# Deeper rings and earlier cuts for the pairs of a message pass that runs inside an attention phase

### What is the reference?

```python
xn = layernorm(x)                                          # (2500, 512)
# message pass: a product with each of 16 relation weights, then rows picked and summed by node
h_self = xn @ W_self.T + b_self
H_all = einsum('rod,nd->rno', W_rel, xn) + b_rel[:, None, :]
agg = segment_sum(H_all[rel, tails], heads) + segment_sum(H_all[rel + 8, heads], tails)
gnn = relu(h_self + agg)
# linear attention, 8 heads of 64
y = layernorm(xn) * ln_gamma + ln_beta
q, k, v = y @ qkv_w.T + qkv_b                              # q and k: elu(.) + 1
kv, k_sum = einsum('bhnd,bhne->bhde', k, v), sum(k)
mix = ((q @ kv) / (q . k_sum + 1e-8)) @ out_w.T + out_b + xn
x = x + gnn + mix
# then a mixture of 8 experts (2 for each row) on layernorm(x), added to x
```

### Which lines change?

176 pairs instead of 186 run in the first phase, and 196 in the attention phase, spread over its steps 0 to 40. There the ring of gathered rows has 7 places instead of 4 (`raw`, and `low` for the low words), and high words and one-hots have 4 instead of 2 (`high`, `hot`); the new places lie in tiles that are free by then, and `ring`, `cuts` and `left` count the places and what must have left them. ScalarE and VectorE handle a pair two places of the step ahead of TensorE (`pair_after`), and VectorE adds the pair of two before ahead of a pair's one-hots and low words, not behind them. The biases of keys, queries and output are no longer added by VectorE: TensorE starts each of those products with one matmul of a 2-row bias (high and low word) against ones, and ScalarE reads keys and queries from PSUM. Attention operations sit at other places within their step, and the input of a step's tile is loaded and normalised a step earlier. Not in the diff below: the loads of the small beta weights go one 128x512 block at a time, two a step, instead of four blocks every other step; the expert weights' third load comes later; the places of the attention's results (`zmix`) and the semaphores of the later gathers follow the new layout.

```diff
@@ -26,6 +26,10 @@
 NP = 2 * SH
+SA = SH - 10
+GA, GB = 4, 7
+STEPS = 44
+PSTEPS = 41
 NX = 8
@@ -52,12 +56,34 @@
+def ring(st):
+    if st < SA:
+        return st % GA, st // GA, st - GA if st >= GA else None
+    n, g = st - SA, (st - SA) % GB
+    before = len(range(g, SA, GA)) if g < GA else 0
+    return g, before + n // GB, st - GB if n >= GB else SA - 1 - (SA - 1 - g) % GA if g < GA else None
+TURNS = [sum(ring(st)[0] == g for st in range(NP)) for g in range(GB)]
+def cuts(st):
+    return st % 2 if st < SA else (st - SA) % 4
+def left(st):
+    return max(st - 1, 0) if st < SA + 2 else SA + max(st - SA - 3, 0)
 def pairs_of_tile(q, i):
...
     n, first, last = NT * (q - QS - 1) + i, 3, NT * R
-    at = [SH * max(0, t - first) // (last - first) for t in (n, n + 1)]
+    at = [SA * max(0, t - first) // (last - first) for t in (n, n + 1)]
     return range(*at)
@@ -71,14 +97,19 @@
-    first, steps = 2, 44
-    if it < first or s % 2 == 0 and s:
+    if not 0 <= it < PSTEPS:
         return None
-    a, b = (SH * (t - first) // (steps - first) for t in (it, it + 1))
-    n = b - a
-    at = (1, 3, 5, 7, 0)[:n]
-    order = sorted(at)
-    return SH + a + order.index(s) if s in order else None
+    a, b = ((NP - SA) * t // PSTEPS for t in (it, it + 1))
+    places = sorted((1, 3, 5, 7, 0, 4)[:b - a])
+    return SA + a + places.index(s) if s in places else None
+def pair_after(it, s):
+    return pair_of_step(it + (s + 2) // 8, (s + 2) % 8)
+FIRST = [pair_of_step(0, s) for s in range(2) if pair_of_step(0, s) is not None]
...
@@ -219,19 +252,27 @@
-        def even(st):
-            return G[:, 2 * (st % 4), :]
-        def odd(st):
-            return G[:, 2 * (st % 4) + 1, :]
-        def both(T, st):
-            return T[:, 2 * (st % 4):2 * (st % 4) + 2, :]
+        def raw(st):
+            g = 2 * ring(st)[0]
+            return G[:, g:g + 2, :] if g < 2 * GA else xb[:, 16 + g:18 + g, :] if g < 12 else xb[:, 20:24:2, :]
+        def low(st):
+            g = 2 * ring(st)[0]
+            xl = xTl[:, :].rearrange("p (a d) -> p a d", d=D)
+            return Gr[:, g:g + 2, :] if g < 2 * GA else xl[:, g - 4:g - 2, :] if g < 12 else xl[:, 0:4:2, :]
+        def high(st):
+            c = cuts(st)
+            return spp[:, c] if c < 2 else xTh[:, (12 + 2 * c) * D:(14 + 2 * c) * D].rearrange("p (a d) -> p a d", a=2)
+        def hot(st):
+            c = cuts(st)
+            return ohr[:, c] if c < 2 else xTl[:, 3 * D + (c - 2) * 2 * P:3 * D + (c - 1) * 2 * P].rearrange("p (a d) -> p a d", a=2)
...
         def pair_bank(st):
-            return psb[6 + st % 2 if st < SH else st % 2]
+            return psb[6 + st % 2 if st < SA else st % 2]
...
@@ -490,11 +543,16 @@
                     pool.wait_ge(S("tb_ok"), 1)
-                wait(pool, "st_pe", st - 3)
-                for t, landed, to in ((2 * st, f"g_even{st % 4}", even(st)), (2 * st + 1, f"g_odd{st % 4}", odd(st))):
+                g, _, gone = ring(st)
+                if gone is not None:
+                    pool.wait_ge(S("st_pe"), gone + 1)
+                elif st >= SA:
+                    pool.wait_ge(S("rg_pe"), 1)
+                for j in range(2):
+                    t, landed = 2 * st + j, row_sem(j, g)
                     pool.indirect_dma_start(
-                        out=to, out_offset=None, in_=hh_d if st < SH else ht_d,
-                        in_offset=bass.IndirectOffsetOnAxis(ap=tbl[:, t, 0:1], axis=0)).then_inc(S(landed), 16)
+                        out=raw(st)[:, j, :], out_offset=None, in_=hh_d if st < SH else ht_d,
+                        in_offset=bass.IndirectOffsetOnAxis(ap=tbl[:, t, 0:1], axis=0)).then_inc(landed, 16)
...
@@ -530,10 +588,13 @@
                     act.wait_ge(S("tb_ok"), 1)
-                act.wait_ge(S(f"g_even{st % 4}"), 16 * (st // 4 + 1))
-                wait(act, "st_pe", st - 1)
-                act.wait_ge(S(f"g_odd{st % 4}"), 16 * (st // 4 + 1))
-                act.activation(spp[:, st % 2], both(G, st), ACT.Copy).then_inc(S("st_hi"), 1)
+                g, turn, _ = ring(st)
+                act.wait_ge(row_sem(0, g), 16 * (turn + 1))
+                wait(act, "st_pe", left(st))
+                if st == SA + 2:
+                    act.wait_ge(S("h_pe"), NT * NQ)
+                act.wait_ge(row_sem(1, g), 16 * (turn + 1))
+                act.activation(high(st), raw(st), ACT.Copy).then_inc(S("st_hi"), 1)
@@ -593,38 +654,42 @@
                 for s in range(8):
-                    if s == 1 and A is not None:
-                        z_part(A)
-                    if s == 3 and V is not None:
+                    st = pair_after(it, s)
+                    if st is not None:
+                        hi_pair(st)
+                    if s == 1 and V is not None:
                         o_hi(V)
-                    if s == 5 and V is not None:
-                        y_res(V)
-                    if s == 6 and B is not None:
-                        act.wait_ge(S("m_k2"), B + 1)
-                        act.activation(kE, kb, ACT.Exp, bias=vbias[:, B:B + 1])
-                        act.activation(kR, kb, ACT.Relu, bias=vbias[:, B:B + 1]).then_inc(S("m_e"), 1)
-                    if s == 6 and Q is not None:
-                        act.wait_ge(S("m_k2"), NT + Q + 1)
-                        act.activation(kE, kb, ACT.Exp)
-                        act.activation(kR, kb, ACT.Relu).then_inc(S("m_e"), 1)
-                    if s == 7 and A is not None:
-                        xm_part(A)
-                    if s == 7 and U is not None:
+                    if s == 3 and B is not None:
+                        act.wait_ge(S("m_k"), B + 1)
+                        wait(act, "m_k3", B)
+                        act.activation(kE, psb[2][:], ACT.Exp, bias=vbias[:, B:B + 1])
+                        act.activation(kR, psb[2][:], ACT.Relu, bias=vbias[:, B:B + 1]).then_inc(S("m_e"), 1)
+                    if s == 3 and Q is not None:
+                        act.wait_ge(S("m_k"), NT + Q + 1)
+                        act.wait_ge(S("m_k3"), NT + Q)
+                        act.activation(kE, psb[2][:], ACT.Exp)
+                        act.activation(kR, psb[2][:], ACT.Relu).then_inc(S("m_e"), 1)
+                    if s == 5 and B is not None:
+                        act.wait_ge(S("m_p1"), B + 1)
+                        wait(act, "m_kv", B)
+                        act.activation(vt, psb[3][:], ACT.Copy).then_inc(S("m_v"), 1)
+                    if s == 5 and U is not None:
                         act.wait_ge(S("q_tr"), U + 1)
...
                         act.activation(qT, psb[7][:], ACT.Copy).then_inc(S("q_t"), 1)
-                    if s == 7 and B is not None:
-                        act.wait_ge(S("m_p1"), B + 1)
-                        wait(act, "m_kv", B)
-                        act.activation(vt, psb[3][:], ACT.Copy).then_inc(S("m_v"), 1)
-                    st = pair_of_step(it, s)
-                    if st is not None:
-                        hi_pair(st)
+                    if s == 5 and A is not None:
+                        xm_part(A)
+                    if s == 6 and V is not None:
+                        y_res(V)
+                    if s == 7 and it < 2 * NT:
+                        z_part(it)
...
             act.wait_ge(S("nb2"), 1)
+            for st in FIRST:
+                hi_pair(st)
             for it in range(STEPS):
@@ -680,9 +745,9 @@
         def _(pe):
-            def three(ps, lh, ll, rh, rl):
+            def three(ps, lh, ll, rh, rl, first=True):
                 for k in range(KC):
-                    a = pe.matmul(ps, lh(k), rh(k), start=k == 0, stop=False)
+                    a = pe.matmul(ps, lh(k), rh(k), start=first and k == 0, stop=False)
                     a = pe.matmul(ps, lh(k), rl(k), start=False, stop=False)
@@ -712,8 +777,8 @@
                 for j in range(2):
-                    pe.matmul(ps, ohr[:, st % 2, j, :], spp[:, st % 2, j, :], start=j == 0, stop=False)
-                    a = pe.matmul(ps, ohr[:, st % 2, j, :], Gr[:, 2 * (st % 4) + j, :], start=False, stop=j == 1)
+                    pe.matmul(ps, hot(st)[:, j, :], high(st)[:, j, :], start=j == 0, stop=False)
+                    a = pe.matmul(ps, hot(st)[:, j, :], low(st)[:, j, :], start=False, stop=j == 1)
                 a.then_inc(S("st_pe"), 1)
@@ -736,9 +801,12 @@
-            def proj(ps, s, q, name):
+            def proj(ps, s, q, name, bias=None):
+                if bias is not None:
+                    pe.matmul(ps, onr, HSr[0:2, bias, :], start=True, stop=False)
                 three(ps, lambda k: mxh(s)[:, k * P:(k + 1) * P], lambda k: mxl(s)[:, k * P:(k + 1) * P],
-                      lambda k: hi_of(q, k), lambda k: lo_of(q, k)).then_inc(S(name), 1)
+                      lambda k: hi_of(q, k), lambda k: lo_of(q, k),
+                      first=bias is None).then_inc(S(name), 1)
...
@@ -770,15 +838,17 @@
```

(146 more changed lines are left out.)

1 line of the change is left out of this document (removed).

### What does the profiler show before the change?

The page is one execution under the profiler, slowest core; times in us unless marked ns, Lnnn a source line. Parts: engine busy times, 40 slices in busy tenths (PEclk is TensorE's granted clock), DMA queues, the critical chain, the costliest instruction groups (busy, mean ns, idle before and its releaser), DMA issues. The chain is left out here.

```text
span 2341.8 us, 29861 instructions
## 1 busy us (share of the span) xinstructions
PE 2084.8 (89%) x9564; PEld 1620.7 (69%) x9564; DVE 1812.3 (77%) x3623; ACT 733.5 (31%) x1022; POOL 1328.0 (57%) x1198
## 2 busy tenths in 40 slices
PE   5999899999999999999998888887688888558995
PEld 4878777777787887878876566666566766456871
DVE  5698988998888888888887576676688888784446
ACT  4100000000023333333332454555466655441110
POOL 1007777777367777777775465576566656103225
PEclk9999999999999999999999799998799999778995
DMA  5533322222067878877878565555565556434547
GB/s 202 177 113 114 113 91 78 90 88 73 21 208 246 247 235 247 248 243 238 249 243 208 179 208 168 172 171 149 157 185 172 179 179 157 140 126 140 165 142 243
DMA packets 175698, 398.54 MB, mean 170 GB/s; under 512 B 35368, under 2 KB 35752, under 8 KB 175544
## 3 DMA queue, kind: packets, MB, share of 16 engines
q0 software_dynamic: 77216, 218.64, 33.4%
q1 hardware_dynamic: 98328, 177.99, 21.6%
HBM read 283.99 MB, written 112.53 MB: 169 GB/s over the span
## 5 line engine op out<-in xcount | busy, mean ns | idle before, releaser
L685 PE MATMUL ps<-Wh,xTh 128*128 128x512 f32 x1600 | 649.1, 406 | 21.5 <-DVE Wl L289 9.8
L687 PE MATMUL ps<-Wh,xTl 128*128 128x512 f32 x1600 | 631.3, 395 | 0.0
L686 PE MATMUL ps<-Wl,xTh 128*128 128x512 f32 x1600 | 631.3, 395 | 0.0
L495 POOL DMA_INDIRECT G<-h_tails,tbl x372 | 431.9, 1161 | 298.4 <-PE ps L716 204.8
L536 ACT ACTIVATE spp<-G 128x1024 fp32r<-128x1024 f32 x372 | 391.9, 1057 | 656.4 <-PE ps L716 305.5
L495 POOL DMA_INDIRECT G<-h_heads,tbl x372 | 458.5, 1233 | 194.6 <-issue 122.2
L1075 DVE TENSOR_TENSOR Gr<-G,spp 128x1024 fp32r<-128x1024 f32 x372 | 454.4, 1222 | 141.0 <-ACT spp L536 140.6
L475 POOL DMA_INDIRECT table_scratch<-msg x333 | 332.3, 998 | 220.6 <-DVE msg L1005 119.3
L715 PE MATMUL ps<-spp,ohr 128*128 128x512 f32 x744 | 313.0, 421 | 123.1 <-DVE acc L1081 121.4
L685 PEld LDWEIGHTS ps<-Wh,xTh 128*128 128x128 f32 x1600 | 305.2, 191 | 93.0 <-DVE Wl L289 10.7
L687 PEld LDWEIGHTS ps<-Wh,xTl 128*128 128x128 f32 x1600 | 304.3, 190 | 67.3
(11 more groups left out here) (263 smaller groups left out, 2423.4 us busy)
## 6 DMA issues: line engine op xcount, KB each, us to landing
h_heads<-HS SPq DMA_DIRECT2D x160, 256.0 KB, 2.0
h_tails<-HS SPq DMA_DIRECT2D x160, 256.0 KB, 3.7
Wraw<-in_w_all SPq DMA_DIRECT2D x84, 256.0 KB, 3.8
xb<-xn_scratch SPq DMA_DIRECT2D x60, 256.0 KB, 3.6
h_heads<-Wraw SPq DMA_DIRECT2D x47, 256.0 KB, 2.0
xb<-in_betw SPq DMA_DIRECT2D x8, 1024.0 KB, 7.2
G<-h_heads,tbl POOLq DMA_INDIRECT x372, 4.6
G<-h_tails,tbl POOLq DMA_INDIRECT x372, 3.9
```

Source lines behind the costliest of these rows:

```text
L495: pool.indirect_dma_start(out=to, out_offset=None, in_=hh_d if st < SH else ht_d, in_offset=bass.IndirectOffsetOnAxis(ap=tbl[:, t, 0:1], a ...
L685: a = pe.matmul(ps, lh(k), rh(k), start=k == 0, stop=False)
L686: a = pe.matmul(ps, lh(k), rl(k), start=False, stop=False)
L687: a = pe.matmul(ps, ll(k), rh(k), start=False, stop=k == KC - 1)
```

### What were the times without the change?

| | |
|---|---|
| timed runs (3) | median 2353.99 us, 2347.67 to 2354.79 |
| profiled execution | 2343.53 us, span 2341.8 us |
| TensorE busy | 2084.8 us (89% of the span) |
| VectorE busy | 1812.3 us (77%) |
| GpSimd busy | 1328.0 us (57%) |
| ScalarE busy | 733.5 us (31%) |
| granted TensorE clock, mean | 0.94 |
| first phase | up to about 1294 us |
| attention phase | about 1294 to 2013 us |

### What did the forecast say?

No engine was full; coupled latencies were taken to bound the attention phase, 719 to about 630 us (-89). About -10 us before it, given back for loads and end steps, left -89 us: 2265 us, range 2200 to 2325.

### What happened to the run time?

The kernel now needs 4.4% less time.

The changed kernel takes 2247.66 us (median of 4, 2245.67 to 2251.87); the kernel before, timed beside it, 2354.15 us (2347.67 to 2354.79). The ratio is 0.9556, 95% interval 0.9534 to 0.9577: 106 us or 4.4% faster. The profiled executions have spans of 2341.8 and 2245.8 us, 96 us apart; the one of before was some 10 us under its median.

The account below looks back on a forecast made before the run.

Parts of the forecast that it names:

- no engine was full in that phase: Attention phase, 719 us: VectorE busy 537 us, TensorE 598 us, overlap counted; the engines wait for each other around each pair.
- the attention phase: The phase from 1294 to 2013 us, 44 steps of 16.3 us: forecast to get 89 us shorter.
- a coupled total of 630 us: Attention phase: engines near 520 to 560 us, still coupled, make about 630 us.
- VectorE's floor: Attention phase: 537 us busy, less 41 for bias adds, plus 23 for ten moved pairs, 519 us.
- TensorE's 598 us: Attention phase: TensorE's busy time, overlap counted, taken from the profile before the change.
- GpSimd's: Attention phase: floor of 510 us, from 372 tail gathers of 1.16 us plus 0.21 us of issue.
- the step that said why: Attention phase: waits are a loop of latencies; cutting pairs two places ahead, with four places and seven-deep gathers, opens it.
- the sum: Whole kernel: -89 us in the attention phase, about -10 us in the phase before, 10 us given back; -89 us.
- VectorE's relief: Attention phase: 60 bias adds of 0.68 us taken from VectorE, lowering its floor by 41 us.
- ten pairs fewer in the first phase: Phase before attention: 40 matmuls of 0.44 us overlapped fall away, about -10 us where TensorE is at 94%.
- The 60 bias matmuls: Attention phase: 60 short matmuls given to TensorE, at most 0.44 us each, 26 us, overlapped.
- The 10 us put down for changed loads and the steps at either end: Allowance that gives back the 10 us gained in the phase before, for changed loads and steps at either end.

### Why the prediction of a large gain was right, and where one of its steps was wrong

**The main cause** of the 106 us is a new common order of the engines in the attention phase: ScalarE and VectorE cut a pair two places of the step ahead of TensorE, and the attention's operations stand at places that fit it. Neither half gains without the other. With all of the change but the look-ahead the kernel took 2376.7 us, 1.1% more than before the change; with all of it but the new places (the loads still in their new order) 2528.3 us, 7.6% more; the look-ahead alone on the old kernel took 2468.6 us, 5.2% more. Both halves, with the old number of places in both rings and VectorE's old amount of work, took 2307.2 us, a ratio of 0.981: 44 of the 106 us. The wider rings and 41 us less of work on VectorE bring the rest, about 60 us, on top of that order. No run has them on the old order in full, so what they would bring without the new one isn't shown. Singly undone in the changed kernel, two places for cuts instead of four cost 24 us, four for gathered rows instead of seven 34 us, and 60 doubled operations of VectorE 48 us.

**Right: no engine was full in that phase, and the time lay in waits.** The attention phase went from 739.6 to 657.8 us with TensorE busy 607 and 609 us. TensorE's idle time fell from 133 to 49 us: its wait of 114.0 us for the add into acc is gone, its weight loads wait 65 instead of 138 us for low words, and 39.5 us of such waiting are left before the pairs' matmuls. The chain of work that ended last shows it too, here from 1660 to 1960 us before and from 1595 to 1876 us after. The first three entries before are VectorE's low words, issue and VectorE's adds, 35%; the first five after are all TensorE's, 66%.

```profile
by line: DVE Gr L1075 12.4%; issue 12.3%; DVE acc L1081 10.7%; PE ps L715 6.6%; PE ps L685 5.9%; PE ps L686 5.8%; ACT spp L536 5.7%; PE ps L687 5.6%; PE ps L716 4.8%; DVEq L1078 4.5%; ACT xb L566 4.2%; DVE xb L1175 3.4%; DVE xTl L1201 3.2%;
```

```profile
by line: PE ps L780 15.0%; PE ps L750 14.0%; PE ps L781 13.8%; PE ps L752 11.4%; PE ps L751 11.4%; PE ps L888 6.9%; PE ps L806 5.2%; PE ps L868 3.1%; PE ps L889 2.7%; DVE Gr L1146 2.7%; issue 2.5%; PE ps L856 2.5%; PE ps L814 2.3%; DVE acc 
```

(The page of before gives TensorE 12% of the chain and the page after 81%, but the chain of before is followed back to 1650 us only, so these two shares can't be compared.) The Trainium skill says in "Perfetto Trace Analysis", "Identifying the Most-Contended Engine", that matmul busy time is no good measure of how close TensorE is to its roofline, since pipelined instructions look smaller in the trace. These traces agree: 607 us of busy time hold 2754 matmuls before, and 609 us hold 2854 after.

**Right in size, by luck in part: the attention phase.** It was put at -89 us, by floors of 519 us for VectorE, 510 us for GpSimd and 598 us for TensorE, and a coupled total of 630 us. It came to -82 us. VectorE's floor was close (531.7 us busy). TensorE's 598 us came out at 609 us, but by luck: nothing had been added for the 100 more matmuls, and the higher clock made up for them. With ten pairs moved and nothing else TensorE was busy 627 us at a clock of 0.90. GpSimd's was too low: a gather took 1.21 us on average instead of 1.16, and where it waits for no engine the full 0.3 us of issue stands before it. The groups of the tail gathers in the changed kernel:

```profile
L553 POOL DMA_INDIRECT G<-h_tails,tbl x210 | 251.0, 1195 | 76.0 <-issue 58.2 <-PE ps L781 17.8
L553 POOL DMA_INDIRECT xb<-h_tails,tbl x162 | 197.5, 1219 | 59.0 <-issue 44.8 <-PE ps L781 14.3
```

The four numbers 251.0, 197.5, 58.2 and 44.8 make 551.5 us where 510 were forecast: averaging the issue time over gathers that had waited for something else anyway (77.3 us over 364) gave 0.21 us each. It also left out the 20 gathers of the ten pairs that moved, though VectorE's floor had them; 16 of them fall into the phase, 17 us. From 1284 to 1876 us GpSimd is busy 453 us and has 104 us of issue, 94% of these 592 us, so the gathers leave little room for a still faster phase.

**Wrong in part: the step that said why.** It read the waits as a loop of latencies that the look-ahead opens by itself, given four places for cuts and seven for rows. The look-ahead is needed: all of the change without it takes 130 us more. But it isn't enough, and the new places of the attention's operations, which the sum put at nothing, decide whether it gains or loses. With the look-ahead and the deeper rings, but the attention's operations at their old places within the step, the kernel was 7.6% slower than before. In its trace VectorE waits 3.07 us for a pair's product and then has nine operations of pairs (adds, one-hots, low words) to do before it finishes the keys, while TensorE stands 3.54 us for those keys. As each engine follows one fixed order here, running ahead on the pairs made the attention late until its operations were moved forward too.

**Too small: what VectorE's relief is worth.** The 41 us of bias adds went into the sum as a lower floor. In the changed kernel 41 us of added work cost 48 us in the attention's own stages and 34 us in the pairs' part. VectorE is idle in 126 of 658 us, and added work costs nearly its full length even so. How much the real removal brought can't be read off more exactly, as 40 of the 60 adds also stood between TensorE's product and ScalarE's exp, and the doubled operations don't.

**Small terms.** For ten pairs fewer in the first phase 10 us were forecast; it is 15.1, and 16.6 us with that move alone. 40 matmuls of 0.23 us are 9.2 us of it, and TensorE's waits for low words in the second half of that phase fell from 12.7 to 4.2 us. The same move costs 27.7 us in the old attention phase and so gains nothing alone (ratio 1.0019). The 60 bias matmuls take 30.2 us of overlapped busy time, 26 were forecast. The 10 us put down for changed loads and the steps at either end can't be read off by themselves; behind the attention phase the kernel takes 0.9 us more.

**The clock, left out of the sum.** The granted clock of the phase rose from 0.91 to 0.97. With the attention's operations at their old places the two levels of the clock, 2.4 and 1.2 GHz, can be seen around a wait of TensorE of 3.54 us: the last matmuls of 128x512 before it start 0.23 us apart, the next ones behind it 0.43 us apart. The granted clock is 0.94 from 1504 to 1512 us, the wait included, and 0.53 from 1512 to 1522 us.

```profile
1506.97 0.39 PE L781 MATMUL ps<-Gr,xTl 128*128 128x512 f32 x1
1507.20 0.39 PE L780 MATMUL ps<-xTh,xTl 128*128 128x512 f32 x1
1507.43 0.40 PE L781 MATMUL ps<-Gr,xTl 128*128 128x512 f32 x1
...
1515.38 0.63 PE L781 MATMUL ps<-Gr,ohr 128*128 128x512 f32 x1
1515.81 0.63 PE L780 MATMUL ps<-spp,ohr 128*128 128x512 f32 x1
1516.23 0.63 PE L781 MATMUL ps<-Gr,ohr 128*128 128x512 f32 x1
```

The Trainium skill gives 426.7 and 215.7 ns from start to start for 512 columns ("TensorE: Matmul & The Clock Gate", "Wait — 56ns, not 53.3ns?"); the trace agrees at the lower level and has 0.23 us at the higher.

740 us at 0.91 lack 67 us of full clock and 658 us at 0.97 lack 20: as an estimate, up to 47 of the 82 us are clock that came back once the waits had gone, less what fell into idle time. No run separates this share of the gain, but some show its size the other way round. With 2854 matmuls in the phase each time, TensorE is busy 609 us at 0.97 in the changed kernel, 685 us at 0.86 without the look-ahead, and 743 us at 0.82 with the attention's operations at their old places. That is 76 of the 129 us and 134 of the 279 us by which these two phases are longer. Most of it is the clock, as an estimate: 609 us stretched by 0.97/0.86 and 0.97/0.82 would be 687 and 720 us. So the waits of TensorE cost more here than their own length, since its matmuls were slower as well.

### What carries over to other kernels?

When several streams share in-order engines, a look-ahead for one stream is a change to all: list for each engine what now stands in front of the operation that TensorE wants next, and move that operation forward in the same edit. Test both halves, since one without the other can lose: the look-ahead without the moved operations lost 5% and 8% here, the moved operations without the look-ahead 1%. Wider rings and less work on the second-busiest engine add their part once the order fits, and their prices when undone one at a time (24, 34 and 48 us) don't add up to what they bring together (60 us).

### What was not expected of the hardware?

Work added to an engine that is busy 81% of a stretch can cost about its full length: VectorE's 41 us more came out as 34 to 48 us. TensorE's clock has a part in it: it was 0.96 and 0.95 in these runs' attention phases instead of 0.97, and the same 2854 matmuls kept it busy 617 and 631 us instead of 609 us. And the wait for gathered rows shows how little a large wait can be worth: 215 us of ScalarE's waiting for rows in the attention phase, against 12 us in the changed kernel, cost 34 us of time when the rows had four places instead of seven.
